# A two-layer decoder on one core: the rows stage of the second layer in another order, and filler products on TensorE behind the recurrence

**Trace summary.** How to read it: one execution, slowest core, us unless ns; L and a number is a source line. 1 busy time by engine, 2 the same in 40 slices (tenths; PEclk the granted TensorE clock), 3 DMA queues, 4 the chain that set the end, 5 groups by cost and what they waited for, 6 DMA issues and landing times.

```text
span 1071.9 us, 17896 instructions
## 1 busy us (share of the span) xinstructions
PE 950.6 (89%) x5351; PEld 791.6 (74%) x5351; DVE 783.9 (73%) x2029; ACT 581.5 (54%) x1375; POOL 421.5 (39%) x490
## 2 busy tenths in 40 slices
PE   6999999999998799997875589876979999999994
PEld 6899999999985557765763478774756888888883
DVE  4666666666668655723888999836778999999995
ACT  3666666666667534344685233425655555555554
POOL 3565666565654426535512566623561000000001
PEclk9999999999998689998996778887989999999998
DMA  6232323232314103341102122001006656666551
GB/s 248 76 102 83 108 81 110 81 103 88 107 69 158 40 12 80 80 60 33 30 11 79 41 79 79 1 1 59 1 20 172 168 162 175 178 176 171 162 147 39
DMA packets 46978, 98.29 MB, mean 92 GB/s; under 512 B 7105, under 2 KB 23169, under 8 KB 45778
## 3 DMA queue, kind: packets, MB, share of 16 engines
q1 hardware_dynamic: 44466, 92.64, 27.9%
q0 software_dynamic: 2464, 5.05, 2.4%
HBM read 75.25 MB, written 22.41 MB: 91 GB/s over the span
## 4 chain that ended last, share of the span: by engine, by line
PE 39%; issue 19%; POOL 18%; DVE 14%; ACT 5%; DMA 2%; SPq 1%; POOLq 0%; ACTq 0%; DVEq 0%
PE PS L1805 8%; PE PS L1806 8%; PE PS L1807 8%; POOL P L660 7%; POOL WS L669 3%; PE PS L2023 3%; POOL WS L665 2%; DVE keep L1611 2%; DVE rb L1624 2%; PE PS L2037 2%; PE PS L1966 1%; PE PS L1972 1%; ACT Xp L442 1%; DVE dfb L1616 1%; PE PS L448 1%
## 5 line engine op out<-in xcount | busy, mean ns | idle before, releaser
L660 POOL TENSOR_TENSOR P<-P,rl 128x256 f32<-128x256 f32 (+1 forms) x130 | 104.8, 827 | 119.8 <-DVE rl L1233 119.8
L435 POOL TENSOR_TENSOR rs<-ms,neghalf 128x4 f32<-128x4 f32 (+1 forms) x28 | 25.9, 927 | 309.5 <-DVE nm L429 309.3
L1226 DVE CUSTOM_DVE_ANT_0 P<-PS,cmask 128x128 f32<-128x128 f32 (+1 forms) x260 | 77.1, 353 | 70.5 <-issue 70.4
L1151 ACT ACTIVATE FG<-PS 128x512 f32<-128x512 f32 x112 | 67.0, 598 | 104.3 <-PE PS L1807 104.3
L881 ACT ACTIVATE P<-P,mn 128x128 f32<-128x128 f32 (+1 forms) x260 | 114.3, 444 | 1.9 <-DVE mn L1226 1.9
L1805 PE MATMUL PS<-XTh,W 128*128 128x512 f32 x256 | 102.2, 399 | 1.9 <-DMA W<-w3s 1.2
L1806 PE MATMUL PS<-XTl,W 128*128 128x512 f32 x256 | 101.1, 395 | 0.0
L1807 PE MATMUL PS<-XTh,W 128*128 128x512 f32 x256 | 101.1, 395 | 0.0
L1876 PE MATMUL PS<-VO,PT 128*128 128x128 f32 x804 | 100.6, 275 | 0.0
L1876 PEld LDWEIGHTS PS<-VO,PT 128*128 128x128 f32 x804 | 95.0, 192 | 0.0
L1791 DVE TENSOR_TENSOR FU<-FG,PS 128x512 f32<-128x512 f32 x112 | 77.1, 688 | 24.3 <-PE PS L1807 24.3
(11 more groups left out here) (446 smaller groups left out, 2647.8 us busy)
## 6 DMA issues: line engine op xcount, KB each, us to landing
GI<-coef SPq DMA_DIRECT2D x56, 256.0 KB, 4.1
GW<-coef SPq DMA_DIRECT2D x56, 256.0 KB, 4.1
w3s<-WS SPq DMA_DIRECT2D x32, 384.0 KB, 2.6
W<-w3s SPq DMA_DIRECT2D x32, 384.0 KB, 3.2
Wb<-decay SPq DMA_DIRECT2D x7, 1024.0 KB, 4.6
WR<-in_w SPq DMA_DIRECT2D x32, 192.0 KB, 2.4
WR<-in_w SPq DMA_DIRECT2D x16, 256.0 KB, 2.8
w12f<-WS SPq DMA_DIRECT2D x16, 256.0 KB, 2.1
```

The costliest lines, as they stand in the source:

```text
L660: last = pool.tensor_tensor(v, v, f, ALU.mult)
L1151: act.activation(FG[:, k % 2, :], bank(4 + k % 2), ACT.Silu).then_inc(sem("fg_done"), 1)
L1226: dve.tensor_tensor_reduce(out=P[:, slot, c:c + w], in0=scores(par, q), in1=cmask[:, 256 - w:256], scale=1.0, scalar=3e38, op0=ALU.add, op ...
```

**Starting point.**

| what | value |
|---|---|
| median of 3 runs | 1067.22 us (1064.26 to 1069.69) |
| the profiled execution | 1073.62 us, its span 1071.9 us |
| mean granted TensorE clock | 0.927 |
| busy, TensorE / VectorE / ScalarE / GpSimd | 89% / 73% / 54% / 39% of the span |
| rows stage | about 488 to 575 us |
| recurrence | about 575 to 710 us |
| granted clock, 500 to 510 us | 0.66 |
| granted clock, 510 to 550 us | 1.00 |
| granted clock, 715 to 730 us | 0.50 |
| granted clock, 730 to 735 us | 0.82 |
| granted clock, 740 to 745 us | 0.50 |

**Task.**

```python
q = (x @ W_q.T).reshape(Bx, Sx, H, DH); k = (x @ W_k.T).reshape(Bx, Sx, H, DH); v = x @ W_v.T
b = (q * k).sum(-1) * SCALE
alpha = (x @ W_alpha_w.T + W_alpha_b).reshape(Bx, Sx, H, DH)
a = -jax.nn.softplus(alpha).sum(-1)
...
def step(carry, inp):
    ln = _stable_lse(a_t + ln, b_t)
    dec = a_t[..., None] + nm
    new = b_t[..., None] + vl_t[:, None, :]
    m = jnp.maximum(dec, new)
    ssum = sg * jnp.exp(dec - m) + vs_t[:, None, :] * jnp.exp(new - m)
    ...
    y = (nsg * jnp.exp(nm - ln[..., None])).sum(-2)
...
x = _layernorm(x + _L1_attn_ref(...))
x = _layernorm(x + _L1_xattn_ref(ctx_1024, x, L1_xattn_Wq))
x = _layernorm(x + _L1_ffn_ref(x, ...))
```

**Change tried.** In the rows stage ScalarE's norm of a pair is taken one pair later in its list, the selectors are written by GpSimd behind its last factors, VectorE's signed values stand ahead of the odd tile's products (and the first pairs' statistics ahead of the first products), TensorE's second pair sum is ahead of the wait for the shared sums and the transposed first pair, and its last tile's products are in front of the decay broadcast. The last two shared sums go through other PSUM banks. Behind the recurrence TensorE gets 10, 20 and 5 products of 128 x 128 whose results nobody reads.

```diff
 # GpSimd
             ln_factors(pool, 2, B - 1)
+            pool.wait_ge(sem("sel32_done"), 1)
+            for b in range(4):
+                pool.tensor_copy(dsel[b][:, :, :], sel32[:, 8 * b:8 * b + 8].rearrange("p (h o) -> p h o", o=1)
+                                 .to_broadcast([64, H1, 128])).then_inc(sem("dsel_done"), 1)
 # ScalarE
-            def selector(b):
-                act.wait_ge(sem("sel32_done"), 1)
-                act.activation(dsel[b][:, :, :], sel32[:, 8 * b:8 * b + 8].rearrange("p (h o) -> p h o", o=1).to_broadcast([64, H1, 128]),
-                               ACT.Copy).then_inc(sem("dsel_done"), 1)
...
             pair_norm(0)
             pair_hi(0)
+            pair_norm(1)
             query_and_decay(0)
-            pair_norm(1)
             pair_hi(1)
             query_and_decay(1)
-            pair_norm(2)
             for b in range(1, B):
                 query_and_decay(2 * b)
                 if b + 1 < B:
+                    pair_norm(b + 1)
                     pair_hi(b + 1)
...
-                if b == 7:
-                    first_weights(0)
                 query_and_decay(2 * b + 1)
-                if b + 2 < B:
-                    pair_norm(b + 2)
                 if b == 6:
                     decay_high(0)
-                if b <= 4:
-                    selector(b - 1)
+            first_weights(0)
             first_weights(1)
 # VectorE
             pair_stats(0)
             for c in range(2, NC_):
-                add_shared(c, c - 2)
+                add_shared(c, 4 + c)
             pair_lo(0)
-            products_and_sums(0)
             pair_stats(1)
             signed_values(0)
+            products_and_sums(0)
             pair_stats(2)
             pair_lo(1)
+            signed_values(1)
             products_and_sums(1)
-            signed_values(1)
...
+                if b + 1 < B:
+                    signed_values(b + 1)
                 products_and_sums(2 * b + 1)
                 if b == 5:
                     decay_levels(0)
-                if b + 1 < B:
-                    signed_values(b + 1)
 # TensorE
-            pe.wait_ge(sem("shared_added"), on("shared_added", 2))
-            for c in range(2, NC_):
-                shared_T(c, c - 2)
-            pe.wait_ge(sem("l1_split"), 5)
             pe.wait_ge(sem("ht_done"), on("ht_done", NT))
             pe.wait_ge(sem("yt_done"), on("yt_done", NT))
+            for c in range(2, NC_):
+                shared_T(c, 4 + c)
+            pe.wait_ge(sem("l1_split"), 5)
...
-                pe.wait_ge(sem("shared_added"), on("shared_added", NC_))
+                pe.wait_ge(sem("shared_added"), on("shared_added", b // 2 + 1))
...
             pair_T(0)
+            pair_sum(1)
+            pe.wait_ge(sem("shared_added"), on("shared_added", NC_))
             pe.wait_ge(sem("ln_lo"), NC_ + 1)
             token_products(0)
-            pair_sum(1)
             values(0)
...
             token_products(T - 2)
+            token_products(T - 1)
...
             weights_out(0, 0, first=True)
-            token_products(T - 1)
             weights_out(0, 1, first=True)
...
-            in_turn(lambda c: ln_transpose(pe, 3, c), context_scores, 1)
+            def keep_clock(n, b):
+
+                for _ in range(n):
+                    pe.matmul(bank(b)[:, 0:128], ident[:, :], ident[:, :], start=True, stop=True)
+
+            for c in range(2):
+                ln_transpose(pe, 3, c)
+            keep_clock(10, 7)
+            context_scores(0)
+            for c in range(2, NC_):
+                ln_transpose(pe, 3, c)
+                context_scores(c - 1)
+            context_scores(NC_ - 1)
+            keep_clock(20, 7)
             for t in range(T):
                 pe.wait_ge(sem("e_prob"), t // 8 + 1)
...
+            keep_clock(5, 0)
             in_turn(lambda c: ln_transpose(pe, 4, c), router_step, 2)
```

**Predicted.** The prediction took a loop across engines, with no engine full, to bound the pair-by-pair stage. 1067.2 less 10.5 for that stage and 3 for the clock behind the recurrence gave 1054 us, 8 in 10 between 1048 and 1061.

**Effect.** Run time went down by 1.2%.

The kernel after the change takes 1055.44 us (median of 4 runs, 1050.72 to 1057.91) where the kernel before takes 1067.33 us (4 runs, 1064.26 to 1069.69). The ratio is 0.9883, with a 95% interval of 0.9856 to 0.9910: 11.9 us faster.

The account below looks back on a forecast made before the run.

Parts of the forecast that it names:

- pair-by-pair rows stage: Stage before the recurrence, no engine full: start, loop and last tile together save 10 to 11 us, all on the path.
- The start: Start of the rows stage: the second norm no longer waits 4.65 us for statistics behind the first products; some 4 us.
- The loop: Rows stage: older statistics for the norm and selectors on GpSimd cut a pair from 8.7 to about 7.8 us; 4 us.
- The 7.8: Rows stage: us a pair should take after the change, as VectorE's own work, instead of 8.7.
- The last tile: End of the rows stage: its products ahead of the decay broadcast end VectorE's 2.56 us wait for the Sigmoid; 2.5 us.
- The fillers: Behind the recurrence: holding TensorE's clock saves up to 5 us in scores and transposes, 1 in the router; 3 counted.
- The rival: Rows stage: signed values wait 1.5 us in each of eight pairs; fillers delay scores, transposes 4 us: about 1075; slower 0.03.

**Why the prediction was right, and where it was not.**

The prediction was 1054 us, between 1048 and 1061, as 1067.2 less 10.5 for the pair-by-pair rows stage and 3 for the clock behind the recurrence. Measured were 1055.44 us.

**The main cause is the new order of the rows stage**, where the 16 tiles of tokens are normed, multiplied and summed before the recurrence. It went from 86.15 to 74.28 us in the two traces. Without the fillers the kernel still took 1059.43 us against 1067.42, and its stage 74.39 us. The gain lay on the path, as predicted, since the recurrence starts when the stage ends. Of the 11.9 us, 2.1 go with TensorE's clock and not with the waits that the prediction counted: the old order took 84.06 us when the clock was high at the stage's start (the kernel before with the fillers alone). Against that trace the stage gained 9.8 us, where 10.5 were predicted: 4.1 up to the third tile's products, 4.1 from there to the 11th tile's, 2.7 behind the 15th tile's, less 1.1 in between.

**The start (some 4 us predicted).** The second pair's norm waited 4.65 us for statistics that stood behind the first tile's products. With the start alone put back in the old order, that wait returned and the stage took 3.2 us longer. The size was near; what the prediction did not see is that the norm now stands ahead of the first Abs and waits 3.18 us for its factors itself. So the first products start 9.96 us into the stage, and 7.89 us with the old start: 2.1 us of the gain are paid back at once.

**The loop (4 us predicted).** Each pair had taken 8.7 us because products, statistics, factors, norm, Sigmoid and the next products followed one another. After the change it is 7.0 where the pair doesn't wait, shorter than the 7.8 predicted, with VectorE busy 9.6 us of ten. VectorE's products of the fifth and seventh tile, before:

```profile
521.65 0.69 DVE L1523 TENSOR_REDUCE PROD<-ZA 128x16 f32<-128x512 f32 x1 [1.42 <-ACT ZA L1003]
...
530.34 0.69 DVE L1523 TENSOR_REDUCE PROD<-ZA 128x16 f32<-128x512 f32 x1 [1.55 <-issue]
```

and after:

```profile
511.93 0.68 DVE L1517 TENSOR_REDUCE PROD<-ZA 128x16 f32<-128x512 f32 x1
...
518.97 0.68 DVE L1517 TENSOR_REDUCE PROD<-ZA 128x16 f32<-128x512 f32 x1
```

The 7.8 was meant as VectorE's own work, put at 7.6 us a pair; but VectorE is busy 6.9 us in such a pair before and 6.8 after, so that figure was too high. From the third to the 11th tile's products it is 34.93 us before and 30.90 after, 4.0 us less. That this is the predicted 4 is partly luck: two of the four pairs gained 1.65 us each, one 0.7, and the one with the logarithm nothing (8.9 us in both). The prediction told the norm's later place and the selectors' as one step, and the two don't add up. With the norm put back and the selectors still on GpSimd a pair took 7.76 us and the stage 74.49; with the selectors put back on ScalarE and the norm late, 7.20 and 75.00. With the rest of the new order in place each alone brings nearly all of it, and the second one 0.2 to 0.7 us. The kernel with the norm put back was even the fastest of all by its median (1052.07 us), though its first stretch, which the edit doesn't touch, was 3.1 us shorter than that of after. A kernel with the norm and the selectors both put back, and only the signed values moved, wasn't run.

**A price that the prediction left out.** GpSimd writes the four selectors at 539.70 to 544.08 us, just when VectorE computes the decay levels. Two of its instructions there, VectorE's timeline of after:

```profile
541.92 1.31 DVE L1538 TENSOR_TENSOR_SCAN mb<-AB 32x256 f32<-32x256 f32 x1
543.27 1.08 DVE L1540 TENSOR_TENSOR EE<-AB,mb 32x256 f32<-32x256 f32 x1
```

and with the selectors on ScalarE:

```profile
546.90 0.67 DVE L1541 TENSOR_TENSOR_SCAN mb<-AB 32x256 f32<-32x256 f32 x1
547.61 0.41 DVE L1543 TENSOR_TENSOR EE<-AB,mb 32x256 f32<-32x256 f32 x1
```

That is 0.64 + 0.67 = 1.3 us. All five kernels that copy on GpSimd show these longer times (1.31 to 1.32 and 1.07 to 1.08 us), the three others 0.67 and 0.41. The product at 540.00, which reads one input from PSUM, took 0.68 us within the same copies, as it does elsewhere. From the 11th to the 15th tile's products after takes 20.38 us and before 19.24, so this stretch gives back 1.1 us. In the kernel with the selectors on ScalarE it takes 21.17, for another reason: VectorE waits 1.98 us there for the signed values. The Trainium skill, in "SBUF — State Buffer", section "SBUF: two separate sides", says that VectorE and GpSimd share a pair of ports, that VectorE takes it for an instruction with two SBUF inputs when GpSimd's reads SBUF too, and that whoever comes second is held up in full. The trace agrees for these two, which read both inputs from SBUF as the copies do; that they were held up in full isn't visible, since they lost 0.64 and 0.67 us where a copy takes 1.1.

**The last tile (2.5 us predicted).** VectorE waited 2.56 us for the last tile's Sigmoid, whose products stood behind the decay broadcast. With that tile put back, and ScalarE's first copy of the weights with it, the wait was 2.70 us and the stage 2.87 us longer. Right in mechanism and size.

**The fillers (3 us predicted).** From the first score product to the first product with the values it is 17.33 us before and 11.99 after, 5.3 us, the whole of the 5 that the prediction allowed at most; 12.0 us in each of the six kernels with fillers, 17.2 and 17.3 in the two without. The kernel before with the fillers alone took 1062.51 us against 1067.42. For this stretch the term was under-sized: the clock stayed at 1.00 through all of it. (The eight score products that the prediction speaks of are four, of two instructions each.) But the five fillers ahead of the router, where the prediction allowed 1 us, don't keep the clock up. Windows of after (granted clock third from the right):

```profile
722.00:724.00 2.00, 1.33 (x5) 0.64 (x4) 1.95 (x11) 2.00 (x7) 1.16 (x3) 0.75 0.47 104
724.00:726.00 2.00, 2.00 (x6) 1.35 (x6) 0.73 (x2) 2.00 (x6) 1.92 (x14) 0.50 1.00 387
...
730.00:732.00 2.00, 2.00 (x7) 1.50 (x6) 1.05 (x2) 0.80 (x2) 0.00 (x0) 0.50 0.00 0
```

and of before:

```profile
740.00:742.00 2.00, 1.58 (x5) 0.73 (x4) 1.93 (x12) 2.00 (x6) 1.15 (x3) 0.50 0.45 133
742.00:744.00 2.00, 2.00 (x6) 1.35 (x6) 0.82 (x2) 2.00 (x6) 1.92 (x14) 0.50 0.88 300
744.00:746.00 2.00, 2.00 (x8) 1.34 (x6) 0.83 (x2) 1.83 (x5) 0.42 (x2) 0.64 0.87 330
```

The clock falls in the router with and without fillers, 1.3 us after its first transposes start in before and 3.7 us in after, and in after it stays low until about 733 us, through all four of its products. This stretch took 18.4 to 18.7 us in five kernels and 20.4 in three, all three with fillers: where it comes, it costs 2.0 us. The three with 20.4 us are just those that have both the fillers and the low clock of the next paragraph at the recurrence's end. After without its fillers took 18.57 us here. So in after they go with 17.20 - 11.99 = 5.2 us of gain and 1.8 of loss, net 3.4, close to the 3 us predicted; in the old order 5.3 less 0.3, with 4.9 timed. Whether they cause the 1.8 is open, as three kernels with them took 18.4 to 18.7 and each has one trace.

**A loss that wasn't seen.** From the recurrence's start to the scores it is 139.8 and 139.9 us in the two kernels with the old rows order and 141.1 to 141.8 in the six with the new one, 1.2 to 2.0 us more, though nothing in it changed. In after it sits at its end, where TensorE's last products with the scans' results (32 products, 64 instructions) took 9.04 us against 7.41. The row of after, then that of before:

```profile
687.91 9.04 PE L2164 MATMUL PS<-wo1e,rb 128*128 128x128 f32 x64
```

```profile
702.29 7.41 PE L2169 MATMUL PS<-wo1e,rb 128*128 128x128 f32 x64
```

The clock was low during the slower one; the first two windows are of after, the last of before:

```profile
688.00:690.00 2.00, 2.00 (x13) 2.00 (x14) 1.89 (x1) 0.00 (x0) 0.00 (x0) 0.71 0.00 0
690.00:692.00 2.00, 2.00 (x12) 2.00 (x11) 1.24 (x7) 0.00 (x0) 0.65 (x1) 0.50 0.00 0
```

```profile
704.00:706.00 2.00, 2.00 (x21) 2.00 (x20) 1.62 (x7) 0.00 (x0) 0.27 (x1) 1.00 0.00 0
```

With the norm or the last tile put back it sits elsewhere: there VectorE's last scan waited 2.21 and 2.32 us for the broadcast on TensorE, 0.92 in the others. TensorE stood idle shortly before in both (1.55 us in after and 1.44 before), so that idleness hardly tells the two apart. That the low clock meets other work when the stage ahead is shorter is what the rows show; what sets its moment is open, and so is why the new order always paid.

**The rival** (signed values, now ahead of the odd tile's products, waiting for TensorE in each pair: 1075 us) shows in two pairs of after only, with 0.70 and 0.80 us. In the middle the statistics stand in between, as the prediction said. Its terms, 12 us of waits and 4 us for the fillers on 1067.2, less 6.5 for the start and the last tile, add up to 1077 rather than 1075. Its price of a filler, 0.25 us at half clock, is that of the full clock: ten took 2.40 us at 1.00.

The sum over the two traces: 11.9 us in the stage and 5.3 from scores to values, less 1.8 in the recurrence, 2.0 in the router and 0.4 behind, make 13.0 us, or 10.9 without the 2.1 of the clock at the stage's start; 11.9 were timed. So the predicted gain of 13.5 us came near for two reasons. Its mechanisms for the stage were right and their sum (10.5 us) near the 9.8 measured. And partly it was luck: the term for the clock behind the recurrence (3 us, 5.3 measured in its stretch) was too small, while 3.8 us of losses in the recurrence and the router weren't in it at all.

**What to carry to other kernels.**

When several engines hand a pair of tiles around, look for the loop whose latency exceeds the busiest engine's own time, and cut it once: taking a norm from an older pair, or taking a copy off the engine in the loop, each sufficed here beside the other moves, and doing both added next to nothing. Filler products into a known wait of TensorE brought 5.3 us where the wait was followed by products on the path, and didn't keep the clock up where TensorE worked in short bursts. Look also at the stretch behind the one that they speed up: here it took 1.8 us longer with them, in one trace of each kernel. Before copying on GpSimd what ScalarE can copy, see what VectorE reads at that time.

**What was new of the hardware.**

- During GpSimd's copies (64 x 1024, four in 4.38 us) two VectorE instructions with both inputs in SBUF took 1.31 us instead of 0.67 and 1.08 instead of 0.41; a product with one input in PSUM kept its 0.68 us.
- TensorE's granted clock fell to 0.50 in the router while TensorE worked in bursts of 1.5 us (busy 1.33 of 2 us), with five filler products (717.73 to 719.11 us) some 4 us ahead of the fall at 723 us, and stayed there for some 9 us. It also fell at 688 to 692 us of after, with TensorE busy 2.00 of 2 us in each of these two windows. In the Trainium skill, "TensorE: Matmul & The Clock Gate", section "What's actually happening", the clock is gated by how busy TensorE has been recently. The scores and transposes agree (17.3 us without fillers, 12.0 with); the fall at 688 us came after 1.55 us of idleness, and none came in before after 1.44 us at the same place.
- ScalarE's change of its function tables cost 1.28 us, and the Sigmoid began right behind it, at 495.32 after a load at 494.03. The Trainium skill, "ScalarE: Activation LUTs", section "What ACT_TABLE_LOAD costs", has the same 1283 ns but adds a drain of 1380 ns. No such gap is in this trace, where the instruction ahead of the load had ended at 494.00, and the measurement decides.
